# Moving a tile's second layer norm ahead of two halves of the last operands, on three engines' queues

## The chip, the cores and the metric

One core of a Trainium2 chip runs the whole program. The metric is the device time of one execution in microseconds. The kernel before took 1527.48 us, the median of three runs from 1526.88 to 1529.1.

The engines are TensorE (PE in the profile; PEld is its loading of weights), VectorE (DVE), ScalarE (ACT), GpSimd (POOL) and SyncE (SP), which only issues DMAs here. Each runs its own instructions strictly in the order in which the program has them, and they meet through semaphores.

## The reference

An input x of 2 x 4096 tokens of 256 channels passes a time-mixing block and a feed-forward block, each behind a layer norm and with the input added:

```
x = x + attn(layernorm(x))       # mixes with the token before, projects to k, v, r,
                                 # runs the WKV recurrence over time, y = sigmoid(r) * wkv, projects by W_o
x = x + ffn(layernorm(x))

ffn(x):  h = silu(x @ w1.T * s1) * (x @ w2.T * s2)       # 256 -> 1024
         h = gelu(h @ h1.T * sh1)                        # 1024 -> 1024, weights -1, 0, 1
         h = gelu(h @ h2.T * sh2)                        # 1024 -> 1024
         return h @ w3.T * s3                            # 1024 -> 256
```

All arrays are float32. layernorm(x) is (x - mean) / sqrt(var + 1e-5) over the channels.

## The kernel before

**Tiles.** The tokens are taken in 16 tiles of 512 (256 of each sequence). One loop of 15 passes does the feed-forward block of tile i and, in the same pass, the time-mixing block of tile i + 1; the feed-forward block of the last tile stands behind the loop. `NT - 1` is that last tile.

**The two 1024 x 1024 layers** are each done with 7 products of 512 x 512 blocks in place of 8 (`step(i, l, s)` for layer l and product s). Each float32 operand is split into a rounded part and a rest: `hi...` on ACT copies `blocks8` to `op_hi` (rounding it), `lo...` on DVE subtracts `op_hi` from `blocks8` into `op_lo`, and PE multiplies both by the weights. A name as hiG21 or loG21 means the split of the block G21, one of four quarters of the last layer's output (G12, G22, G11, G21) after the gelu. On ACT `g21(i, 1)` is the gelu of that quarter, four instructions.

**The last product**, `last(i, between)`, lines 562 to 591, multiplies the four quarters by w3. PE takes them in the order G12, G22, G11, G21, and waits before each for its `lo`: 16 matmuls each. After G22 it releases `finish(i, 1, 1)` on DVE, which scales one half of the output by s3 into `out_tok` (the tile `mix_v`); after G21 `finish(i, 2, 0)`, the other half. Between G11 and G21 PE calls `between`, which is `transpose_x2` for the next tile: eight transposes of its normalised x1, for which it waits for `act_norm2`, that is for ln2.

**The second layer norm of tile t = i + 1.** ACT copies x1 out of PSUM (`copy_x1`, line 726). DVE computes the statistics (`ln2_statistics`, 1158) and a first guess of the inverse root (`seed`, 1030). POOL refines the guess with three Newton steps (`newton_steps`, 1516): 14 small instructions, each waiting for the one before but for the second, the last giving `offset`. ACT then normalises (`ln2`, line 682: it waits for `pool_rstd`, and is four instructions of line 673). PE transposes; ACT rounds the transposed x2 (`round_x2`), DVE makes its rest (`rest_x2`, 1162), and with both PE can start the gate of the next pass (`gate`, 497).

**What sets the order.** Nothing but the order in which the code is written for each engine: lines 593 to 620 for PE, 908 to 964 for ACT, 1404 to 1466 for DVE, 1569 to 1575 for POOL. POOL's part of a pass is the Newton steps of the first norm, the numerator of the recurrence, the Newton steps of the second norm, and `add_out(i)`, line 1543, the two stores that add the output to what lies in memory, each behind its `finish`.

Of the kernel before, what the change touches and what calls it, by code (L numbers as in the profile page):

```python
# [133 lines left out]
def build(nc, x, vectors, w_mix, w_ffn, s3, out):  # L134
# [26 lines left out]
    with ExitStack() as ctx:  # L161
# [8 lines left out]
        def tally(name, per, unit=1, ahead=1):  # L170
            return Tally(ctx, nc, name, per, unit, ahead)
# [82 lines left out]
        def by_block(ap):  # L254

            return ap.rearrange("p (b d) -> p b d", b=NB)
# [40 lines left out]
        def rounded(copy, a, n):  # L297
# [8 lines left out]
        WHOLE = Mixing(ctx, nc, "", DC, range(n_seq), HALVES, SEG, [BANK[b] for b in (6, 7, 6, 7)], by_block(norm[:]),  # L306
                       Chain(ctx, nc, "dve_chain", 40), Chain(ctx, nc, "pool_chain", 28), ahead=1)
# [28 lines left out]
        dve_seed, pool_rstd = tally("dve_seed", 2), tally("pool_rstd", 2)  # L336
# [329 lines left out]
        def _(act):  # L666
# [4 lines left out]
            def normalise(s, src, done):  # L671
                for b in s.blocks:
                    done.add(act.activation(s.tok[:, b, :], src[:, b, :], ACT.Identity, bias=offset[:, b:b + 1], scale=rstd[:, b:b + 1]))
# [8 lines left out]
            def ln2(s, t):  # L682
                if s is WHOLE:
                    act.wait_ge(pool_rstd.sem, pool_rstd.at(t - 1, 2))
                else:
                    act.wait_ge(first_moments, 2)
                act.wait_ge(s.act_x1.sem, s.act_x1.at(t))
                normalise(s, x1_next, s.act_norm2)
# [90 lines left out]
            def p5(i, l):  # L779
                part(i, l, T1, Z, C22, act_p5)  # L780
# [4 lines left out]
            def gelu(l, block, src, c, m, done):  # L785
                done.add(act.activation(blocks8[:, block, c, :], src, ACT.Gelu, scale=(sh1, sh2)[l][:, m:m + 1]))  # L786
# [16 lines left out]
            def g21(i, l):  # L803
                act.wait_ge(pe_half.sem, pe_half.at(i, 2 * STEPS * (l + 1)))
                for c in range(QC):
                    gelu(l, B21, X[l][:, c * SEG:(c + 1) * SEG], c, QC + c, act_g21)
# [37 lines left out]
            def hiG21(i):  # L844
                act.wait_ge(act_g21.sem, act_g21.at(i))
                hi(B21, ALL, act_hiG21)
# [61 lines left out]
            with act.Fori(0, NT - 1) as i:  # L908
                silu(i, 0)
                silu(i, 1)  # L910
                silu(i, 2)
                silu(i, 3)
                hi01(i, 0)
                silu(i, 4)
                ln1(WHOLE, i + 1)
                silu(i, 5)
                hi01(i, 1)
                silu(i, 6)
                copy_x(WHOLE, i + 1)
                hi45(i, 0)  # L920
                silu(i, 7)
                hi23(i, 0)
                hi45(i, 1)
                copy_kvr(WHOLE, i + 1, [0])
                hi23(i, 1)
                p1(i, 0)
                copy_kvr(WHOLE, i + 1, [1])
                copy_kvr(WHOLE, i + 1, [2])
                g11(i, 0)
                hiB11(i)  # L930
                p5(i, 0)
                copy_kvr(WHOLE, i + 1, [3])
                hi6(i)
                u2(i, 0)
                exp(WHOLE, i + 1, 0)
                exp(WHOLE, i + 1, 1)
                exp(WHOLE, i + 1, 2)
                g12(i, 0)
                g22(i, 0)
                hiB22(i)  # L940
                hiT1(i)
                copy_kvr(WHOLE, i + 1, [4])
                g21(i, 0)
                hiT23(i)
                exp(WHOLE, i + 1, 3)
                p1(i, 1)
                hiB21(i)
                copy_kvr(WHOLE, i + 1, [5])
                exp_r(WHOLE, i + 1)
                p5(i, 1)  # L950
                seed_x(WHOLE, i + 1)
                u2(i, 1)
                g12(i, 1)
                hiG12(i)
                hiT4(i)
                g22(i, 1)
                hiG22(i)
                copy_x1(WHOLE, i + 1)
                g11(i, 1)
                hiG11(i)  # L960
                g21(i, 1)
                hiG21(i)
                ln2(WHOLE, i + 1)
                round_x2(WHOLE, i + 1)
            i = NT - 1
            silu(i, 0)
# [41 lines left out]
        def _(dve):  # L1008
# [21 lines left out]
            def seed(s, t, blocks, done):  # L1030

                b = slice(blocks[0], blocks[-1] + 1)
                h, y = half_var[:, b], rstd[:, b]
                settle(s, t)
                link(s, dve.tensor_scalar(h, moments[:, b, 1], LN_EPS, 0.5, ALU.add, ALU.mult))
                settle(s, t)
                link(s, dve.tensor_scalar(shifted[:, b], h.bitcast(I32), 1, None, ALU.arith_shift_right))
                settle(s, t)
                done(dve.tensor_scalar(y.bitcast(I32), shifted[:, b], -1.0, float(RSQRT_SEED), ALU.mult, ALU.add))  # L1040
# [117 lines left out]
            def ln2_statistics(s, t):  # L1158
                dve.wait_ge(s.act_x1.sem, s.act_x1.at(t))
                statistics(s, t, x1_next)  # L1160
# [112 lines left out]
            def loT4(i):  # L1273
                dve.wait_ge(act_hiT4.sem, act_hiT4.at(i))
                lo(T4, ALL, dve_loT4)

            def loG12(i):
                dve.wait_ge(act_hiG12.sem, act_hiG12.at(i))
                lo(T1, ALL, dve_loG12, B12)
# [5 lines left out]
            def loG11(i):  # L1285
                dve.wait_ge(act_hiG11.sem, act_hiG11.at(i))
                lo(B11, ALL, dve_loG11)

            def loG21(i):
                dve.wait_ge(act_hiG21.sem, act_hiG21.at(i))  # L1290
                lo(B21, ALL, dve_loG21)

            def finish(i, k, j):

                dve.wait_ge(pe_w3.sem, pe_w3.at(i, k))
                dve_fin.add(dve.tensor_tensor(out_tok[:, 2 * j:2 * j + 2, :], Z[:, 2 * D * j:2 * D * (j + 1)].rearrange("p (b d) -> p b d", b=2),
                                              s3_row[:].rearrange("p (a d) -> p a d", a=1).broadcast_to([P, 2, D]), ALU.mult))
# [106 lines left out]
            with dve.Fori(0, NT - 1) as i:  # L1404
                t = i + 1
                dve.wait_ge(ld_x.sem, ld_x.at(t))
                ln1_statistics(WHOLE, t)
                seed(WHOLE, t, WHOLE.blocks, dve_seed.add)
                prod(i, 0)
                prod(i, 1)  # L1410
                t1(i, 0)
                prod(i, 2)
                prod(i, 3)
                lo01(i, 0)
                t1(i, 1)
                prod(i, 4)
                prod(i, 5)
                t23(i, 0)
                lo01(i, 1)
                prod(i, 6)  # L1420
                mix_difference(WHOLE, t)
                mix(WHOLE, t, 0)
                mix(WHOLE, t, 1)
                lo23(i, 0)
                prod(i, 7)
                t23(i, 1)
                lo45(i, 0)
                mix(WHOLE, t, 2)
                lo45(i, 1)
                lo23(i, 1)  # L1430
                t4(i)
                running_max(WHOLE, t, 0)
                running_max(WHOLE, t, 1)
                exponents(WHOLE, t)
                clamps(WHOLE, t)
                lo6(i)
                loB11(i)
                c12(i, 0)
                gain(WHOLE, t)
                c22(i, 0)  # L1440
                t1b(i)
                recurrence(WHOLE, t, 0)
                t23b(i)
                loT1(i)
                recurrence(WHOLE, t, 1)
                loB22(i)
                loT23(i)
                denominator(WHOLE, t)
                loB21(i)
                gated_denominator(WHOLE, t)  # L1450
                invert(WHOLE, t)
                c12(i, 1)
                weigh(WHOLE, t)
                t4b(i)
                c22(i, 1)
                loT4(i)
                loG12(i)
                loG22(i)
                ln2_statistics(WHOLE, t)
                seed(WHOLE, t, WHOLE.blocks, dve_seed.add)  # L1460
                loG11(i)
                loG21(i)
                finish(i, 1, 1)
                rest_x2(WHOLE, t)
                finish(i, 2, 0)
                WHOLE.dve_chain.end_tile()
            i = NT - 1
# [33 lines left out]
            loG12(i)  # L1501
            loG22(i)
            loG11(i)
            loG21(i)
            finish(i, 1, 1)
            finish(i, 2, 0)

# [109 lines left out]
```

## Time and profile before

| | |
|---|---|
| median of three runs | 1527.48 us |
| the profiled execution | 1526.88 us, its span 1525.2 us |
| PE busy | 1484.8 us, 97% |
| PE loading weights | 1324.8 us, 87% |
| DVE busy | 1232.8 us, 81% |
| ACT busy | 1093.4 us, 72% |
| POOL busy | 255.8 us, 17% |
| granted TensorE clock, mean of the span | 0.986 |
| one pass of the loop | 90.37 us, fifteen of them |

The shares say how much each engine does, not which of them sets the time. For that one reads the chain of work that ended last (which engine it runs on) and the list of waits (whether the engine with the most work ever stands still).
### The profile page before, as it was taken

The page shows a single profiled execution, that of the slowest core. Times are in us where ns is not written, and L with a number is a line of the kernel's source. Part 1 is how long each engine was busy: PE and PEld are TensorE (multiplying, and loading weights), DVE is VectorE, ACT ScalarE, POOL GpSimd, SP SyncE. Part 2 cuts the span into 40 slices and gives each one's busy share as a digit, 9 for nine tenths or more (in the row PEclk, how much of TensorE's full clock was granted, in tenths as well). Part 3 has the DMA queues.
Part 4 walks back from the last instruction along what each step waited for, and adds up shares of the span by engine and source line. Part 5 has one row for each costly group of instructions (what it writes and reads, how often), then busy time and mean ns, then how long its engine had stood idle before and what let it go on. Part 6 is the DMA issues. An engine that isn't in the chain of part 4 may idle for free.

```text
span 1525.2 us, 28750 instructions
## 1 busy us (share of the span) xinstructions
PE 1484.8 (97%) x10226; PEld 1324.8 (87%) x10226; DVE 1232.8 (81%) x1595; ACT 1093.4 (72%) x1617; POOL 255.8 (17%) x515
## 2 busy tenths in 40 slices
PE   8499999999999999999999999999999999999997
PEld 5269989898898989989898998989899898998997
DVE  7878787987878888787888878789787878878663
ACT  5858777686867768686776877768686776868664
POOL 0211203112030211204021120301213031120300
PEclk9789999999999999999999999999999999999999
DMA  8957567374665737467474746747565573746663
GB/s 364 370 181 232 142 192 228 110 241 129 203 177 165 244 99 244 117 205 204 141 232 110 237 134 204 216 118 233 136 206 165 178 236 98 249 121 205 179 197 107
DMA packets 95893, 287.78 MB, mean 189 GB/s; under 512 B 9216, under 2 KB 33920, under 8 KB 94848
## 3 DMA queue, kind: packets, MB, share of 16 engines
q1 hardware_dynamic: 87168, 279.11, 56.2%
q0 software_dynamic: 8704, 8.39, 4.7%
q8 instruction: 13, 0.21, 0.1%
q14 instruction: 8, 0.07, 0.0%
HBM read 262.30 MB, written 31.46 MB: 193 GB/s over the span
## 4 chain that ended last, share of the span: by engine, by line
PE 93%; issue 0%; DVE 0%; ACT 0%; POOLq 0%; POOL 0%; DVEq 0%
PE acc L540 28%; PE acc L542 27%; PE att L466 10%; PE acc L514 7%; PE acc L515 7%; PE acc L571 4%; PE acc L573 4%; PE att L476 3%; PE att L445 2%; PE att L515 1%; PE att L514 1%; ACT blocks L786 0%; DVE parts L1236 0%; POOLq L161 0%; DVE op_lo L1193 0%
## 5 line engine op out<-in xcount | busy, mean ns | idle before, releaser
L540 PE MATMUL acc<-op_hi,ring 128*128 128x256 f32 x3584 | 865.2, 286 | 1.4 <-DVE parts L1236 1.4
L542 PE MATMUL acc<-op_lo,ring 128*128 128x256 f32 x3584 | 841.6, 279 | 0.0
L540 PEld LDWEIGHTS acc<-op_hi,ring 128*128 128x128 f32 x3584 | 674.3, 188 | 21.0 <-issue 19.9
L542 PEld LDWEIGHTS acc<-op_lo,ring 128*128 128x128 f32 x3584 | 674.3, 188 | 11.9 <-issue 10.8
L1193 DVE TENSOR_TENSOR op_lo<-blocks,op_hi 128x1024 fp32r<-128x1024 f32 (+1 forms) x272 | 345.9, 1287 | 90.7 <-ACT op_hi L746 88.7
L746 ACT ACTIVATE op_hi<-blocks 128x1024 fp32r<-128x1024 f32 (+1 forms) x272 | 297.4, 1105 | 84.7 <-DVE blocks L1188 81.6
L1538 POOL TENSOR_TENSOR v_sb<-mix_v,v_sb 128x1024 f32<-128x1024 f32 (+1 forms) x17 | 39.0, 2295 | 862.8 <-DVE r_sb L1145 862.8
L514 PE MATMUL acc<-x_hi,w_rnd 128*128 128x512 f32 x448 | 180.3, 402 | 3.0 <-issue 3.0
L515 PE MATMUL acc<-x_lo,w_rnd 128*128 128x512 f32 x448 | 178.4, 398 | 0.0
L786 ACT ACTIVATE blocks<-parts,vec 128x256 f32<-128x256 f32 x256 | 109.2, 497 | 60.9 <-DVE parts L1231 52.6
L786 ACT ACTIVATE blocks<-acc,vec 128x256 f32<-128x256 f32 x256 | 100.3, 475 | 66.8 <-PE acc L542 66.8
L571 PE MATMUL acc<-w_rnd,op_hi 128*128 128x256 f32 x512 | 123.7, 284 | 0.0
L573 PE MATMUL acc<-w_rnd,op_lo 128*128 128x256 f32 x512 | 122.4, 281 | 0.0
L742 ACT ACTIVATE fresh<-acc,vec 128x512 f32<-128x512 f32 x112 | 76.4, 682 | 60.6 <-PE acc L515 60.6
L1179 DVE SCALAR_TENSOR_TENSOR blocks<-acc,vec,fresh 128x512 f32<-128x512 f32 x112 | 82.5, 748 | 35.7 <-PE acc L515 20.1
L1150 DVE RECIPROCAL k_sb<-r_sb 128x512 f32<-128x512 f32 (+1 forms) x34 | 105.2, 3136 | 0.6
L514 PEld LDWEIGHTS acc<-x_hi,w_rnd 128*128 128x128 f32 x448 | 85.0, 190 | 23.8 <-issue 4.6
L515 PEld LDWEIGHTS acc<-x_lo,w_rnd 128*128 128x128 f32 x448 | 85.0, 190 | 19.4
L573 PEld LDWEIGHTS acc<-w_rnd,op_lo 128*128 128x128 f32 x512 | 96.7, 189 | 0.0
L571 PEld LDWEIGHTS acc<-w_rnd,op_hi 128*128 128x128 f32 x512 | 96.3, 188 | 0.0
L768 ACT ACTIVATE parts<-acc 128x1024 f32<-128x1024 f32 x64 | 65.5, 1024 | 36.6 <-PE acc L542 36.6
L1183 DVE TENSOR_TENSOR blocks<-blocks 128x1024 f32<-128x1024 f32 (+1 forms) x80 | 80.5, 1006 | 0.5
(135 smaller groups left out, 1918.4 us busy)
## 6 DMA issues: line engine op xcount, KB each, us to landing
ring<-scratch SPq DMA_DIRECT2D x448, 512.0 KB, 4.2
x_in<-in_x SPq DMA_DIRECT2D x32, 256.0 KB, 4.5
stage<-in_w_ffn SPq DMA_DIRECT2D x4, 2048.0 KB, 22.5
scratch<-stage SPq DMA_DIRECT2D x8, 1024.0 KB, 19.5
out<-x_next SPq DMA_DIRECT2D x32, 256.0 KB, 4.8
out<-mix_v POOLq DMA_DIRECT2D x32, 256.0 KB, 4.4
scratch<-in_w_ffn SPq DMA_DIRECT2D x6, 1024.0 KB, 32.2
w_raw<-in_w_ffn SPq DMA_DIRECT2D x3, 1024.0 KB, 12.6
```

What stands on the lines that cost most here:

```text
L466: mm = pe.matmul(s.banks[KVR_BANK[j]][:, s.cols], wm[:, which, c, e * P:(e + 1) * P], src[:, c, s.cols], start=(c == 0), stop=(c == DC - 1))
L514: pe.matmul(bank[:], w[:, c, m * P:(m + 1) * P], act(x2_hi[:, c, :]), start=(c == 0), stop=False)
L515: mm = pe.matmul(bank[:], w[:, c, m * P:(m + 1) * P], act(x2_lo[:, c, :]), start=False, stop=(c == DC - 1))
L540: pe.matmul(out, act(w), act(op_hi[:, k, c, :]), start=(begins and c == 0 and m % 2 == 0), stop=False, skip_group_check=True)
L542: mm = pe.matmul(out, act(w), act(op_lo[:, k, c, :]), start=False, stop=(c == QC - 1), skip_group_check=True)
L571: pe.matmul(bank, act(op_hi[:, k, c, at:at + P]), w3[:, chunks + c, :], start=(start and c == 0), stop=False, skip_group_check=True)
L573: mm = pe.matmul(bank, act(op_lo[:, k, c, at:at + P]), w3[:, chunks + c, :], start=False, stop=(chunks > 0 and c == QC - 1), skip_group_ch ...
L746: done.add(act.activation(op_hi[:, ks, chunks, :], blocks8[:, src, chunks, :], ACT.Copy))
L786: done.add(act.activation(blocks8[:, block, c, :], src, ACT.Gelu, scale=(sh1, sh2)[l][:, m:m + 1]))
L1150: link(s, dve.reciprocal(k_sb[:, c, s.cols], r_sb[:, c, s.cols]))
L1179: dve_prod.add(dve.scalar_tensor_tensor(dst, by_half(PAIRS[m][1]), s2[:, m:m + 1], by_half(fresh[:, m % 2, :]), ALU.mult, ALU.mult))
L1193: done.add(dve.tensor_tensor(op_lo[:, ks, chunks, :], blocks8[:, src, chunks, :], op_hi[:, ks, chunks, :].bitcast(F32), ALU.subtract))
```

## The change

Nothing is added or left out. On ACT ln2 of the next tile moves ahead of hiG21. On DVE the statistics of the second norm and the seed move ahead of loG12 and loG22, and the first finish moves ahead of loG21, both in the loop and (the finish alone) in the last tile behind it. PE, POOL and SP have the same instructions in the same order.

```diff
@@ ACT, in the loop
                 g11(i, 1)
                 hiG11(i)
                 g21(i, 1)
+                ln2(WHOLE, i + 1)
                 hiG21(i)
-                ln2(WHOLE, i + 1)
                 round_x2(WHOLE, i + 1)
@@ DVE, in the loop
                 t4b(i)
                 c22(i, 1)
                 loT4(i)
+                ln2_statistics(WHOLE, t)
+                seed(WHOLE, t, WHOLE.blocks, dve_seed.add)
                 loG12(i)
                 loG22(i)
-                ln2_statistics(WHOLE, t)
-                seed(WHOLE, t, WHOLE.blocks, dve_seed.add)
                 loG11(i)
+                finish(i, 1, 1)
                 loG21(i)
-                finish(i, 1, 1)
                 rest_x2(WHOLE, t)
                 finish(i, 2, 0)
@@ DVE, the last tile
             loG12(i)
             loG22(i)
             loG11(i)
+            finish(i, 1, 1)
             loG21(i)
-            finish(i, 1, 1)
             finish(i, 2, 0)
```

DVE's queue in the loop, where the statistics begin. L1193 is a `lo`, told apart by the semaphore it waits for (act_hiG12 for loG12); L1024 is the first instruction of the statistics.

```order
 L1236 TENSOR_TENSOR parts<-acc,parts 128x1024 [waits act_p5,pe_half]
 L1193 TENSOR_TENSOR op_lo<-blocks,op_hi 128x1024 [waits act_hiT4]
-L1193 TENSOR_TENSOR op_lo<-blocks,op_hi 128x1024 [waits act_hiG12]
-L1193 TENSOR_TENSOR op_lo<-blocks,op_hi 128x1024 [waits act_hiG22]
 L1159 ISA
 L1024 BN_STATS stats<-x_next 128x6 [waits dve_chain,act_x1]
```

loG12 and loG22 are gone from ahead of the statistics. The next piece is the same queue where the seed ends (L1040); L1296 is a finish and L1165 the rest of x2.

```order
 L1040 TENSOR_SCALAR rstd<-shifted 128x4 [waits dve_chain]
+L1193 TENSOR_TENSOR op_lo<-blocks,op_hi 128x1024 [waits act_hiG12]
+L1193 TENSOR_TENSOR op_lo<-blocks,op_hi 128x1024 [waits act_hiG22]
 L1193 TENSOR_TENSOR op_lo<-blocks,op_hi 128x1024 [waits act_hiG11]
+L1296 TENSOR_TENSOR mix_v<-acc,s_row 128x512 [waits pe_w3]
 L1193 TENSOR_TENSOR op_lo<-blocks,op_hi 128x1024 [waits act_hiG21]
-L1296 TENSOR_TENSOR mix_v<-acc,s_row 128x512 [waits pe_w3]
 L1164 REGISTER_ALU
 L1165 TENSOR_TENSOR x_lo<-att,x_hi 128x512 [waits act_x2] x2
```

Three `lo` instructions now stand in a row behind the seed, and the finish stands between them and loG21. On ACT, at the end of a pass, L786 is a gelu of G21, L746 is hiG21, L673 is ln2 and L736 the rounding of x2:

```order
 L786 ACTIVATE blocks<-acc,vec 128x256 [waits pe_half]
 L786 ACTIVATE blocks<-acc,vec 128x256 x3
-L746 ACTIVATE op_hi<-blocks 128x1024 [waits act_g21]
 L673 ACTIVATE norm<-x_next,offset,rstd 128x256 [waits act_x1,pool_rstd]
 L673 ACTIVATE norm<-x_next,offset,rstd 128x256 x3
+L746 ACTIVATE op_hi<-blocks 128x1024 [waits act_g21]
 L736 ACTIVATE x_hi<-att 128x512 [waits pe_x2T] x2
```

hiG21 now stands behind ln2, and so behind ln2's wait for POOL's `pool_rstd`.

## Rows read from the trace of the kernel before

**Rows 1.** The page, the chain that ended last: share of the span by engine.
```profile
PE 93%; issue 0%; DVE 0%; ACT 0%; POOLq 0%; POOL 0%; DVEq 0%
```

**Rows 2.** Waits of PE from 100 us on: waiter <- releaser: total us, times, longest.
```profile
PE acc L540 <- DVE parts L1236: 1.4, 1, 1.4
```

**Rows 3.** Timeline of PE, `last`: start us, us, engine, line, instruction.
```profile
889.12 0.28 PE L571 MATMUL acc<-w_rnd,op_hi 128*128 128x256 f32 x1
...
892.79 0.28 PE L573 MATMUL acc<-w_rnd,op_lo 128*128 128x256 f32 x1
...
894.80 1.04 PE L445 MATMUL att<-ident,norm 128*128 128x128 f32 x8
895.59 0.36 PE L571 MATMUL acc<-w_rnd,op_hi 128*128 128x256 f32 x1
```

**Rows 4.** Timeline of DVE: statistics, end of seed, loG11, loG21, finish; [idle before <- releaser].
```profile
884.35 1.40 DVE L1024 BATCH_NORM_STATS2 stats<-x_next 128x6 f32<-128x256 f32 x4 [0.39 <-ACT x_next L731]
...
886.76 0.17 DVE L1040 TENSOR_SCALAR rstd<-shifted 128x4 int32<-128x4 int32 x1
888.28 1.27 DVE L1193 TENSOR_TENSOR op_lo<-blocks,op_hi 128x1024 fp32r<-128x1024 f32 x1 [1.35 <-ACT op_hi L746]
892.01 1.23 DVE L1193 TENSOR_TENSOR op_lo<-blocks,op_hi 128x1024 fp32r<-128x1024 f32 x1 [2.46 <-ACT op_hi L746]
893.15 0.68 DVE L1296 TENSOR_TENSOR mix_v<-acc,s_row 128x512 f32<-128x512 f32 x1
```

**Rows 5.** Timeline of ACT: hiG11, gelus of G21, hiG21, ln2.
```profile
887.19 1.06 ACT L746 ACTIVATE op_hi<-blocks 128x1024 fp32r<-128x1024 f32 x1
889.32 1.57 ACT L786 ACTIVATE blocks<-acc,vec 128x256 f32<-128x256 f32 x4 [1.07 <-PE acc L542]
890.92 1.06 ACT L746 ACTIVATE op_hi<-blocks 128x1024 fp32r<-128x1024 f32 x1
891.89 2.06 ACT L673 ACTIVATE norm<-x_next,offset,rstd 128x256 f32<-128x256 f32 x4
```

**Rows 6.** Timeline of POOL: first, seventh and last Newton instruction.
```profile
887.01 0.20 POOL L1520 TENSOR_TENSOR mean_neg<-zeros,moments 128x4 f32<-128x4 f32 x1 [11.16 <-DVE rstd L1040]
...
888.55 1.06 POOL L1524 TENSOR_TENSOR newton<-newton,half_var 128x4 f32<-128x4 f32 x1
...
891.36 0.20 POOL L1530 TENSOR_TENSOR offset<-mean_neg,rstd 128x4 f32<-128x4 f32 x1
```

**Rows 7.** Timeline of DVE in the first pass.
```profile
92.03 0.75 DVE L1179 SCALAR_TENSOR_TENSOR blocks<-acc,vec,fresh 128x512 f32<-128x512 f32 x1 [0.39 <-PE acc L515]
92.70 1.22 DVE L1193 TENSOR_TENSOR op_lo<-blocks,op_hi 128x1024 fp32r<-128x1024 f32 x1
93.84 0.68 DVE L1183 TENSOR_TENSOR blocks<-blocks 128x512 f32<-128x512 f32 x1
```

**Rows 8.** Timeline of POOL beside them.
```profile
92.23 0.20 POOL L1526 TENSOR_TENSOR newton<-three_halves,newton 128x4 f32<-128x4 f32 x1
...
92.78 1.20 POOL L1530 TENSOR_TENSOR offset<-mean_neg,rstd 128x4 f32<-128x4 f32 x1
```

**Rows 9.** The chain in the last tile: start us, us, what.
```profile
1478.95 0.14 issue
...
1509.23 1.58 ACT blocks L786 x4
...
1513.15 0.61 DVE mix_v L1296
...
1514.32 1.20 POOL out L1550
1515.52 3.38 issue
```

**Rows 10.** Two stretches: us, busy us (instructions) by engine, PEclk, DMA share, GB/s.
```profile
79.00:86.90 7.90, 4.98 (x12) 3.93 (x13) 1.00 (x4) 1.97 (x2) 0.00 (x0) 0.50 0.83 255
1477.00:1481.00 4.00, 2.59 (x22) 2.42 (x22) 2.64 (x3) 1.99 (x5) 0.00 (x0) 1.00 0.84 291
```

## The prediction

> **What bounds the kernel now.** I read the page's chain first. It runs on TensorE (PE) for 93% of the span and on every other engine for next to nothing [rows 1]. The list of PE's waits from 100 us on holds one entry, 1.4 us in the last tile [rows 2]. So through the fifteen passes of the loop PE never waits: a pass takes as long as PE has work. A move of DVE or ACT work can gain nothing there. It can only lose, if it makes something late for PE. The question for the rest is which of the moved instructions PE waits for, and by what margin they are early.
>
> I then read the timelines of the four engines around the end of one pass (that near 889 us; in each of the other fourteen passes GpSimd (POOL) shows the same delayed instruction of 1.05 to 1.06 us used below). PE begins `last` at 889.12, starts the last matmul before the first `pe_w3` at 892.79, begins the transposes of the next tile's x2 at 894.80 and the product with B21 at 895.59 [rows 3]. These are the four deadlines: loG12 at 889.12, loG22 sixteen matmuls later (0.118 us each: 31 of them lie between 889.12 and 892.79) at 891.0, ln2 at 894.80, loG21 at 895.59. loG11 is due after 32 matmuls, at 892.9.
>
> Before the change loG21 ends at 893.24 [rows 4] and ln2 at 893.95 [rows 5]: 2.35 and 0.85 us early.
>
> **Part one: the statistics ahead of loG12 and loG22 on DVE.** The statistics begin at 884.35, when ACT's copy of x1 is there, and the seed of the root ends at 886.93 [rows 4]. Both loG12 and loG22 lie ahead of them now and are done by then, and DVE is idle for 0.39 us before the statistics, waiting for ACT's x1. So the statistics don't begin earlier: they wait for x1, and that isn't moved. What changes is what stands behind them. Before, DVE is idle from 886.93 to 888.28, then runs loG11 [rows 4]. After, loG12, loG22 and loG11 run in one row: from 886.96, 1.14 us apart (the distance of two such instructions in a row, 92.70 to 93.84 [rows 7]), so starts at 886.96, 888.10 and 889.24; loG11's operand is ready at 888.25 (887.19 + 1.06 [rows 5]). Their ends, 888.2, 889.3 and 890.5, all meet PE's deadlines, the tightest by 0.9 us. Taken by itself DVE loses nothing here.
>
> POOL does. Its Newton steps, 14 small instructions from 887.01 to 891.56 [rows 6], are released by that seed and so lie exactly beside the three loG. One of them takes 1.06 us in place of 0.20: it starts at 888.55 inside loG11 (888.28, 1.27 us long) and ends with it, at 889.61 [rows 4, 6]. The first pass shows both sides of it: while DVE's product with one input in PSUM runs (92.03), POOL's step at 92.23 takes its 0.20; the step that starts at 92.78, 0.08 after the DVE difference of two SBUF inputs, takes 1.20 and ends at 93.98, 0.06 after that difference ends and in the middle of the next DVE instruction (93.84), which also has two SBUF inputs [rows 7, 8]. So a DVE instruction on two SBUF operands holds POOL's, and between two such in a row one POOL instruction gets through. It ends 1.28 us after the start of the DVE instruction that held it.
>
> Without that hold the 14 steps take 891.56 - 887.01 - 0.86 = 3.69 us, 0.277 from start to start. After the change: the first is held by loG12 and ends at 886.96 + 1.28 = 888.24, the second by loG22, 889.38, the third by loG11, 890.52; eleven are left, 11 x 0.277 = 3.05 us, so the offset is ready at 893.57, against 891.56 before. The finish at 893.10 has one SBUF operand and doesn't hold POOL by the row at 92.03; if it did it would add up to 0.68.
>
> On this point the Trainium skill (SBUF — State Buffer, Who interferes with whom) says that DVE and GpSimd share one pair of ports, that an instruction which has it keeps it to its end, and that which was issued first decides. By that rule the lock is given anew for each instruction, which is the forecast below; a DVE that kept it over the whole row would be the second rival. The rows at 92.78 and 93.84 agree with the rule, but they are one case.
>
> **Part two: ln2 ahead of hiG21 on ACT.** Before, ACT goes from the gelus of G21 (end 890.89) to hiG21 (890.92 to 891.98) and then to the four instructions of ln2, 2.06 us [rows 5]; the offset (891.56) is ready by then and costs nothing. After, ln2 waits for the offset, and hiG21, whose input has been ready since 890.89, stands behind it; behind hiG21 stand x2's rounding on ACT, and on DVE loG21, the rest of x2 and the second finish. Chain, with each step's duration from [rows 4, 5]: ln2 893.61 to 895.67 (0.04 from POOL to ACT, my estimate from the other hand-overs in these rows of 0.03 to 0.04); hiG21 starts 0.09 before that end, as ln2 does now behind hiG21, and ends at 896.64; loG21 896.67 to 897.90; PE 0.14 later, the time between the end of DVE's instruction and the matmul that waited for it in the one stall of the trace [rows 9]: 898.04. PE's deadline was 895.59, so it stands still for 2.45 us in all: some 1.0 for ln2 ahead of the transposes (895.67 and 0.14 against 894.80), the rest for loG21 behind them. Nothing of the next gate is late in turn: x2 is rounded while loG21 runs, and its rest is done by 899.3, before the 16 matmuls behind 898.04 end (899.9). Nothing later in the pass gives time back, since PE waited nowhere.
>
> **Part three: finish(1, 1) ahead of loG21.** In the loop it runs at 893.1 (0.3 after the matmul at 892.79 starts) and is done long before the late loG21: nothing. In the last tile there is no ln2 and hiG21 is not late. G21's gelus begin there at 1509.23 [rows 9], and in the loop 0.20 after `last` does (889.32 against 889.12), so `last` begins at 1509.03, its first sum is there at 1509.03 + 3.67 + 0.3 = 1513.0, and the finish, which now starts when loG21 ends, about 1513.1, can't be earlier by more than 0.1. loG21 in turn starts behind it at about 1513.62 and ends at 1514.85, against a need at 1514.7 (48 matmuls of 0.118 behind 1509.03). With 0.14 to PE that is a stall of 0.3. It is hidden: POOL's second store starts at 1518.90, 3.38 us after the issue of the first (1514.32 and 1.20 long) ends, and in between POOL waits for nothing that the chain shows [rows 9], though the data of the second is there at about 1517.5 (64 matmuls, 0.2, and the finish of 0.68). The end moves with the first store, by 0.06 earlier, my value. Bounds for this part: 0.9 gained (a first store so early that the second waits for its data alone, 0.5 behind 1517.5), and 0.3 lost.
>
> **The sum.** 15 x 2.45 = 36.8 us, less 0.06. The profiled execution took 1526.88 us (span 1525.2 and 1.7 around it), 0.6 below the median of 1527.48. 1526.88 + 36.7 = 1563.6, say 1564, 2.4% slower.
>
> **Rivals.**
> *Not slower: POOL isn't held.* If the moved loG pass POOL by (say the hold is a matter of loG11's own data), the 14 steps take 3.69 from 887.01: the offset is there at 890.70, before the gelus end at 890.89. ln2 runs to 892.97, hiG21 to 893.93, loG21 to 895.20, and PE at 895.33 is in time for 895.59. The time is 1526.8, no change. It decides as long as the offset comes before 891.1. For it: only the slack of 0.26. Against it: one step held in every pass, and three instructions of the very form that held it now stand in a row. Half way to it, with only the hold of today (offset at 891.56), loG21 ends at 895.88 and PE loses 0.42 a pass: 1533.
> *POOL is held throughout.* If POOL gets nothing in until loG11 ends, the first step ends at 890.52 and 13 follow: offset at 894.12, 0.55 later, 3.0 us a pass, 1572. One case speaks against it [rows 7, 8]. If two steps get through at the first gap (the first two don't depend on each other), it is 0.28 less than forecast: 1559.
> *The clock falls.* The two stands of 1.0 and 1.4 us leave PE thin for 3.3 us in each pass. The one stand of 1.4 us in the trace left the granted clock at 1.00 (2.4 GHz); behind the long ones of the start it is 0.50 (1.2 GHz) for 4.98 us of PE's work [rows 10], of which half, 2.5 us, is lost. That in every pass is 15 x 2.5 = 38 us more: 1602. In some passes only: between. For it: two stands close together are something the loop has not had.
> *The change doesn't do what it says:* it does move the instructions, but if some other edge held ln2 before, as POOL's add of the output, the offset would not move; POOL's own order is unchanged and its steps come ahead of that store, so I give this nothing of its own.
>
> **How the numbers follow.** Forecast with one or two steps per gap, 1556 to 1567: 64%. Held throughout, about 1572: 13%. Clock falls in some or all passes, 1570 to 1602: 12%. Half way, 1533: 4%. No hold, 1526.8: 4%. Something cheaper than all (a gain at the end beyond 0.2%, which is 3 us; I see at most 0.9): 1%. The last 2% lie between 1535 and 1555. Range 1550 to 1582: it leaves out the upper half of the clock case (6%) and the cases below (11%). A change of 0.2% is about what a measurement of this kernel can tell from none. Faster 1%, same 5%, slower 94%.
>
> **What would show it.** Right: in the profile after, PE waits in the loop for ACT's norm (about 1.0 us, 15 times) and for DVE's op_lo (about 1.4 us, 15 times); three POOL steps of about 1.1 us a pass, and an offset 6.6 us after its first step's release; ACT idle for some 2.7 us ahead of L673 on POOL's offset; a pass longer by 2.45 us; a granted clock of 1.00 throughout. Wrong: a pass as long as now with ln2 right behind the gelus (no hold), one 3.0 longer with no step done while the three loG run (held throughout), matmuls 0.24 apart behind the stands (clock), or a wait of PE for loG12 at the start of `last`, which would put the loss into part one.

## The result and the profile after

The changed kernel takes 1565.91 us (median of 4 runs, 1562.19 to 1568.16), the kernel before 1527.78 us beside it: a ratio of 1.0244, with a 95% interval of 1.0231 to 1.0255. That is 38 us slower; the forecast was 1564.0. The profiled execution of the changed kernel took 1566.22 us, 39.3 more than the one of before.

The page after (span; busy time of the engines; the chain that ended last, by engine):

```profile
span 1564.5 us, 28750 instructions
...
PE 1496.0 (96%) x10226; PEld 1329.3 (85%) x10226; DVE 1229.2 (79%) x1595; ACT 1091.7 (70%) x1617; POOL 282.5 (18%) x515
...
PE 50%; issue 17%; ACT 13%; POOL 10%; DVE 4%; POOLq 1%; ACTq 0%; DVEq 0%
```

The instructions are as many as before, but the chain has left PE: from 93% [rows 1] to 50%, with ACT, POOL and DVE in the rest. The waits of PE from 100 us on, after (engine, line, what it waited for: us in total, times, longest), say where:

```profile
PE acc L571 <- DVE op_lo L1193: 16.7, 15, 1.1
PE att L445 <- ACT norm L673: 9.5, 15, 0.7
PE acc L540 <- DVE parts L1236: 1.4, 1, 1.4
```

Two of these three are new [rows 2], both fifteen times, at the two places that the prediction named. The totals understate them. They make 26.2 us, or 1.75 a pass, because a wait is counted from the modelled end of the matmul before it. The distance between the starts of matmuls doesn't depend on that. After, in the pass whose `last` begins at 911.87 (start us, us, engine, line, instruction, idle before and its releaser):

```profile
911.87 0.28 PE L571 MATMUL acc<-w_rnd,op_hi 128*128 128x256 f32 x1
...
918.33 1.09 PE L445 MATMUL att<-ident,norm 128*128 128x128 f32 x8 [0.63 <-ACT norm L673]
920.54 0.39 PE L571 MATMUL acc<-w_rnd,op_hi 128*128 128x256 f32 x1 [1.12 <-DVE op_lo L1193]
```

The transposes begin 6.46 behind the start of `last`, against 5.68 [rows 3]: 0.78 late. From them to the product with B21 it is 2.21, against 0.79: 1.42 more. Together PE stands for 2.20 us, where 2.45 were forecast.

What releases PE is followed back through the other engines. DVE, same pass:

```profile
907.10 1.40 DVE L1024 BATCH_NORM_STATS2 stats<-x_next 128x6 f32<-128x256 f32 x4 [3.07 <-ACT x_next L731]
...
909.49 0.17 DVE L1040 TENSOR_SCALAR rstd<-shifted 128x4 int32<-128x4 int32 x1
909.57 3.49 DVE L1193 TENSOR_TENSOR op_lo<-blocks,op_hi 128x1024 fp32r<-128x1024 f32 x3
915.86 0.69 DVE L1296 TENSOR_TENSOR mix_v<-acc,s_row 128x512 f32<-128x512 f32 x1 [2.80 <-PE acc L573]
919.26 1.23 DVE L1193 TENSOR_TENSOR op_lo<-blocks,op_hi 128x1024 fp32r<-128x1024 f32 x1 [2.71 <-ACT op_hi L746]
```

POOL, same pass, the Newton steps:

```profile
909.74 1.10 POOL L1520 TENSOR_TENSOR mean_neg<-zeros,moments 128x4 f32<-128x4 f32 x1 [11.14 <-DVE rstd L1040]
910.80 1.18 POOL L1522 TENSOR_TENSOR newton<-rstd 128x4 f32<-128x4 f32 x1
912.06 1.06 POOL L1524 TENSOR_TENSOR newton<-newton,half_var 128x4 f32<-128x4 f32 x1
913.19 0.20 POOL L1526 TENSOR_TENSOR newton<-three_halves,newton 128x4 f32<-128x4 f32 x1
...
915.97 0.20 POOL L1530 TENSOR_TENSOR offset<-mean_neg,rstd 128x4 f32<-128x4 f32 x1
```

ACT, same pass, the gelus of G21, ln2 and hiG21:

```profile
912.07 1.57 ACT L786 ACTIVATE blocks<-acc,vec 128x256 f32<-128x256 f32 x4 [1.07 <-PE acc L542]
916.20 2.08 ACT L673 ACTIVATE norm<-x_next,offset,rstd 128x256 f32<-128x256 f32 x4 [2.56 <-POOL offset L1530]
918.19 1.04 ACT L746 ACTIVATE op_hi<-blocks 128x1024 fp32r<-128x1024 f32 x1
```

Read together: the statistics still start when x1 is there (3.07 us of idle time ahead of them against 0.39 [rows 4], since two loG no longer fill it). The three loG run in one row of 3.49 us. Each of the first three POOL steps takes 1.1 us in place of 0.20, and the fourth takes 0.20 again as soon as the row is over. The first finish, which reads `acc` in PSUM, began at 915.86, and the last step, at 915.97, took its 0.20 beside it. The offset is ready at 916.17. ACT, which had nothing to wait for ahead of ln2 before [rows 5], stands 2.56 us for it, hiG21 stands behind ln2, loG21 behind hiG21, and PE behind loG21.

**Where 39.3 us are.** Passes were read as the distance from one start of `last` to the next on PE's timeline:

| part | us |
|---|---|
| fifteen passes, 2.20 us of stand each | 33.0 |
| three passes that lose 1.52 us more, in PE's clock | 4.6 |
| the stretch ahead of the first `last` (168.24 against 166.19 us) | 2.05 |
| the tail (15.96 us from the start of the last `last` to the end of the span, against 16.17) | -0.2 |

The four make 39.45, against the 39.3 measured. Before, every pass takes 90.37 us. After, they take 92.56, except the first (92.68) and three of 94.08, which follow the starts of `last` at 260.92, 725.24 and 1189.55. What is longer in them shows in windows around the product with B21 (us; busy us and instructions of PE, PEld, DVE, ACT, POOL; granted clock; DMA share; GB/s), after:

```profile
263.90:269.58 5.68, 3.94 (x33) 3.51 (x31) 1.97 (x3) 4.32 (x8) 2.19 (x6) 1.00 0.88 232
269.58:272.76 3.18, 3.18 (x17) 3.18 (x17) 1.15 (x2) 0.95 (x1) 0.00 (x0) 0.58 0.21 33
```

and in PE's timeline there:

```profile
271.69 0.41 PE L573 MATMUL acc<-w_rnd,op_lo 128*128 128x256 f32 x1
271.90 0.41 PE L571 MATMUL acc<-w_rnd,op_hi 128*128 128x256 f32 x1
```

Over the two stands the granted clock is 1.00, and behind the second it averages 0.58: PE is at the lower of its two levels, 1.2 GHz. The matmuls are 0.21 us apart in place of 0.12, so this stretch takes 3.18 us where the other passes need 2.00.

The 2.05 us ahead of the loop are a wait before the first gate matmul, in a part of the program that the change leaves as it was. Chain of before, then chain of after (start us, us, what):

```profile
79.14 2.77 issue
81.92 0.79 PE acc L514
```

```profile
78.54 5.28 issue
83.82 0.79 PE acc L514
```

In the other profiled runs below, with the change or without it, the first `last` begins anywhere from 166.1 to 167.9 us. When the changed kernel was profiled a second time (`after_again`, below) it began at 166.12. So this part is one execution's, and not the change's. The tail, too, is anything from 15.5 to 16.3 us long in the twelve profiles, so its 0.2 can't be put down to the change.

### The profile page after: what moved, and what is told of

Its sections match the earlier page's. It is cut to its first block, busy times and chain, and to the rows that moved or that the text cites. A ratio compares the mean times of both kernels' runs of the same rounds, so it can differ in the third digit from the quotient of the medians.

```text
span 1564.5 us, 28750 instructions
## 1 busy us (share of the span) xinstructions
PE 1496.0 (96%) x10226; PEld 1329.3 (85%) x10226; DVE 1229.2 (79%) x1595; ACT 1091.7 (70%) x1617; POOL 282.5 (18%) x515
## 4 chain that ended last, share of the span: by engine, by line
PE 50%; issue 17%; ACT 13%; POOL 10%; DVE 4%; POOLq 1%; ACTq 0%; DVEq 0%
PE acc L540 13%; PE acc L542 12%; PE acc L514 7%; PE acc L515 7%; PE att L466 7%; ACT op_hi L746 3%; ACT blocks L786 3%; POOL fresh L1541 2%; POOL norm L1539 2%; ACT norm L673 2%; POOL newton L1522 1%; PE acc L571 1%; POOL newton L1524 1%; DVE parts L1236 1%; ACT L712 1%
## 5 line engine op out<-in xcount | busy, mean ns | idle before, releaser
L1193 DVE TENSOR_TENSOR op_lo<-blocks,op_hi 128x1024 fp32r<-128x1024 f32 (+1 forms) x272 | 343.8, 1283 | 68.0 <-ACT op_hi L746 65.9
L746 ACT ACTIVATE op_hi<-blocks 128x1024 fp32r<-128x1024 f32 (+1 forms) x272 | 297.1, 1104 | 83.8 <-DVE blocks L1188 81.2
L786 ACT ACTIVATE blocks<-parts,vec 128x256 f32<-128x256 f32 x256 | 109.2, 497 | 60.9 <-DVE parts L1231 52.6
L786 ACT ACTIVATE blocks<-acc,vec 128x256 f32<-128x256 f32 x256 | 100.6, 476 | 66.7 <-PE acc L542 66.7
L571 PE MATMUL acc<-w_rnd,op_hi 128*128 128x256 f32 x512 | 127.6, 289 | 16.8 <-DVE op_lo L1193 16.7
L573 PE MATMUL acc<-w_rnd,op_lo 128*128 128x256 f32 x512 | 126.1, 286 | 0.0
```

The source lines that it names most:

```text
L571: pe.matmul(bank, act(op_hi[:, k, c, at:at + P]), w3[:, chunks + c, :], start=(start and c == 0), stop=False, skip_group_check=True)
L573: mm = pe.matmul(bank, act(op_lo[:, k, c, at:at + P]), w3[:, chunks + c, :], start=False, stop=(chunks > 0 and c == QC - 1), skip_group_ch ...
L746: done.add(act.activation(op_hi[:, ks, chunks, :], blocks8[:, src, chunks, :], ACT.Copy))
L1193: done.add(dve.tensor_tensor(op_lo[:, ks, chunks, :], blocks8[:, src, chunks, :], op_hi[:, ks, chunks, :].bitcast(F32), ALU.subtract))
```

## Experiments

The theory: the moved loG hold POOL's steps, and the late offset holds ln2 and what ACT queues behind it. Against it stood that the loss is ACT's new order by itself, and that it is DVE's work standing closer together, with POOL only a witness. Later a question was added: what the clock does.

**Each part alone.** Three runs, each of the kernel before with one part of the change.

`ln2_alone`:

```diff
                 g21(i, 1)
-                hiG21(i)
                 ln2(WHOLE, i + 1)
+                hiG21(i)
```

> Of the three moves only ln2 ahead of hiG21; DVE as in the kernel before. Times below count from the start of `last` in a pass. Theory (PE waits for POOL's offset by way of ln2, hiG21 and loG21, and the offset is late because three loG stand beside the Newton steps): here only loG11 does, so the offset is there at 2.44 as before, ln2 runs 2.47 to 4.53, hiG21 to 5.50, loG21 to 6.76, and PE, due at 6.47, loses 0.3 to 0.4 a pass: 1532 to 1534 us, no stand ahead of the transposes, and no fall of the clock. Rival A (the ACT order by itself is what costs, whatever the offset does): most of the 38 us, 1555 or more. Rival B (the cost is in DVE's queue alone): 1527.5.

Measured: 1534.02 us, ratio 1.0044 (1.0028 to 1.0061). A pass takes 90.70, which is 0.33 longer, all of it behind the transposes. ACT, and the one POOL step that is held (of the pass of [rows 3]):

```profile
894.52 2.08 ACT L673 ACTIVATE norm<-x_next,offset,rstd 128x256 f32<-128x256 f32 x4 [0.70 <-POOL offset L1530]
```

```profile
891.49 1.06 POOL L1524 TENSOR_TENSOR newton<-newton,half_var 128x4 f32<-128x4 f32 x1
```

ACT's order by itself, with the offset where it was, costs 6 us of the 38. It is the prediction's "half way" case, found near where it was worked out (1533, with 0.42 a pass in place of 0.33).

`stats_alone`:

```diff
                 loT4(i)
-                loG12(i)
-                loG22(i)
                 ln2_statistics(WHOLE, t)
                 seed(WHOLE, t, WHOLE.blocks, dve_seed.add)
+                loG12(i)
+                loG22(i)
                 loG11(i)
```

> Of the three moves only the statistics and the seed ahead of loG12 and loG22; ACT keeps hiG21 ahead of ln2. Theory: the offset comes at 4.3 after the start of `last` in place of 2.44, ln2 ends at 6.4, the transposes stand for 0.78, and loG21 is in time, so 0.78 a pass, 11.7 us: 1539. The first stand of the two is there alone, and with one short stand the clock should not fall (with the three falls of the changed kernel it would be 1544). Rival A (ACT order alone costs): 1527.5. Rival C (the late loG12 or loG22 stop PE at the start of `last`): a wait of PE there, and no wait for ACT's norm.

Measured: 1555.09 us, ratio 1.018 (1.0163 to 1.0197). The expectation was 16 us short. A pass takes 92.20 and has one stand, of 1.78 us ahead of the transposes. POOL, then DVE beside it:

```profile
908.12 1.19 POOL L1522 TENSOR_TENSOR newton<-rstd 128x4 f32<-128x4 f32 x1
...
910.22 0.20 POOL L1530 TENSOR_TENSOR offset<-mean_neg,rstd 128x4 f32<-128x4 f32 x1
```

```profile
908.03 1.22 DVE L1193 TENSOR_TENSOR op_lo<-blocks,op_hi 128x1024 fp32r<-128x1024 f32 x1 [1.71 <-ACT op_hi L746]
```

What had been overlooked: with hiG21 at its old place, loG21 is on time, and then it falls into the steps itself and holds a fourth. The offset comes 5.3 us behind the start of `last`, against 4.30 in the changed kernel. 1.78 + 0.05 behind the transposes, fifteen times, is 27.5 us against the 27.2 measured. So the size was missed by the very mechanism under test: one DVE difference more beside the steps, one step of 0.20 us more that takes 1.2.

`finish_alone`, here in the loop; the last tile has the same move:

```diff
-                loG21(i)
                 finish(i, 1, 1)
+                loG21(i)
```

> Of the three moves only finish(1, 1) ahead of loG21, in the loop and in the last tile. Theory: nothing in the loop (the finish waits for PE until 4.0 after the start of `last`, loG21 then ends at 5.8, due at 6.47), and 0.1 to 0.2 us less at the end: 1527.3, the same as before. Rival (loG21 behind a finish that waits makes PE wait): 0.1 or more a pass, visible as a wait of PE for DVE's op_lo, 1529 or more.

Measured: 1526.97 us, ratio 0.9996 (0.9987 to 1.0006); passes of 90.37. `no_finish`, the changed kernel with this part undone, is the other side of it:

> The change without the finish's move: statistics ahead of loG12 and loG22, and ln2 ahead of hiG21. The first finish stands behind loG21 and so comes 4.5 us later in a pass, and the rest of x2 behind it. Theory: three loG beside the steps, stands of 0.78 and 1.42 as in the changed kernel; x2's rest ends 0.2 before PE needs it: 1565 to 1567, the same as the changed kernel. If that margin is gone, a wait of PE for x2's rest at the start of the gate, up to 0.3 a pass, 1570.

Measured: 1564.88 us, ratio 1.025 (1.0233 to 1.0267). Part three is worth nothing that can be measured.

**A shorter chain of steps in the same order.** `one_step` is the changed kernel with one Newton iteration for ln2:

```diff
-                for step in range(NEWTON_STEPS):
+                for step in range(NEWTON_STEPS if k == 1 else 1):
```

> The whole change, with one Newton step in place of three for the second norm of the tiles in the loop, so the root is less exact: eight POOL instructions of 0.277 us less. Nothing moves on ACT, DVE or PE. Theory: three of the six instructions left are held as before, the offset is there at 2.1 after the start of `last` in place of 4.30, ln2 ends at 4.2, loG21 at 6.4, PE is in time by a hair: the whole loss goes, 1527 to 1530, and no fall of the clock. Rivals A and C (order on ACT, or DVE's crowd, costs by itself): the time stays at 1566, since neither order is touched.

Measured: 1527.09 us, ratio 0.9998 (0.9988 to 1.0007); passes of 90.37. POOL's last step and ACT's ln2:

```profile
891.48 0.20 POOL L1530 TENSOR_TENSOR offset<-mean_neg,rstd 128x4 f32<-128x4 f32 x1
```

```profile
891.72 2.08 ACT L673 ACTIVATE norm<-x_next,offset,rstd 128x256 f32<-128x256 f32 x4 [0.34 <-POOL offset L1530]
```

DVE and ACT do all that they do in the changed kernel, in the same order; the first three steps are held as there (1.10, 1.18 and 1.06 us), the offset comes 2.08 behind the start of `last`, and the 38 us are gone. As an account of the 38 us both rivals fall by this run, for neither depends on how many steps POOL has.

**The steps off POOL.** `steps_on_dve` keeps ACT's new order and the finish, and does the statistics, the nine Newton instructions and the offset on DVE, behind loG22. The diff shows DVE's order alone:

```diff
                 loT4(i)
-                ln2_statistics(WHOLE, t)
-                seed(WHOLE, t, WHOLE.blocks, dve_seed.add)
                 loG12(i)
                 loG22(i)
+                ln2_statistics(WHOLE, t)
+                newton_dve(WHOLE, t)
                 loG11(i)
```

> ln2 ahead of hiG21 and finish ahead of loG21 as in the change; loG12 and loG22 ahead of the statistics as before; and the Newton steps of the second norm in the loop are done by DVE itself, ten instructions of 0.16 (0.20 apart, as it does them for the first tile) in place of POOL's 14. Theory: DVE has the offset 2.0 after the seed, at 0.2 ahead of the start of `last`; ln2 follows the gelus at 1.8, ends at 3.9, hiG21 at 4.8, loG21 at 6.1, due at 6.47: no stand, 1527.5, the same as before. Rival A (the ACT order costs by itself even with an early offset): 1532 or more. Rival (DVE, with 2 us more a pass in this place, makes loG11 late): a wait of PE at the third quarter.

Measured: 1527.5 us, ratio 1.0002 (0.9992 to 1.0011). The offset on DVE, then ln2 on ACT:

```profile
890.48 0.16 DVE L1068 SCALAR_TENSOR_TENSOR offset<-moments,rstd 128x4 f32<-128x4 f32 x1
```

```profile
892.46 2.08 ACT L673 ACTIVATE norm<-x_next,offset,rstd 128x256 f32<-128x256 f32 x4
```

ln2 stands right behind the gelus and waits for nothing, and no time is lost with ACT's new order. None is gained either, since PE was the bound.

**One loG fewer in the row.** `two_in_row` is the changed kernel with loG12 ahead of the statistics again:

```diff
                 loT4(i)
+                loG12(i)
                 ln2_statistics(WHOLE, t)
                 seed(WHOLE, t, WHOLE.blocks, dve_seed.add)
-                loG12(i)
                 loG22(i)
```

> The whole change, but loG12 stays ahead of the statistics, so that two loG (G22, G11) stand in a row behind the seed in place of three. Theory (each loG beside the Newton steps holds one of them, about 1.0 us with the gaps counted): the second step still slips through between the two, the third is held by loG11 until 0.45 after the start of `last`, eleven are left, so the offset is there at 3.5 in place of 4.30; ln2 to 5.6, hiG21 to 6.6, loG21 to 7.8, PE due at 6.47: 1.4 a pass, no stand ahead of the transposes: 1548 to 1549, and 1.5 more for each fall of the clock. Rival (DVE holds POOL over the whole row, whatever its length): about 0.5 later, 1556. Rival (the loss comes from the place of the statistics, not from how many loG stand beside the steps): 1566.

Measured: 1548.3 us, ratio 1.0139 (1.0122 to 1.0156). DVE's two loG, then POOL (`last` begins at 901.23 here):

```profile
898.92 1.22 DVE L1193 TENSOR_TENSOR op_lo<-blocks,op_hi 128x1024 fp32r<-128x1024 f32 x1
900.39 1.23 DVE L1193 TENSOR_TENSOR op_lo<-blocks,op_hi 128x1024 fp32r<-128x1024 f32 x1 [0.25 <-ACT op_hi L746]
```

```profile
899.09 1.10 POOL L1520 TENSOR_TENSOR mean_neg<-zeros,moments 128x4 f32<-128x4 f32 x1 [11.14 <-DVE rstd L1040]
900.15 0.20 POOL L1522 TENSOR_TENSOR newton<-rstd 128x4 f32<-128x4 f32 x1
900.42 1.25 POOL L1524 TENSOR_TENSOR newton<-newton,half_var 128x4 f32<-128x4 f32 x1
...
904.53 0.20 POOL L1530 TENSOR_TENSOR offset<-mean_neg,rstd 128x4 f32<-128x4 f32 x1
```

Two loG, two held steps, and an offset at 3.50 behind `last`. The two loG aren't quite in a row: the second waits 0.25 us for hiG11, and the second step, at 900.15, runs in that idle time. A pass takes 91.77, 1.40 longer than before, and 15 times that is 21.0 of the 21.5 us measured. The Trainium skill (SBUF — State Buffer, Who interferes with whom) says that the instruction which was issued first keeps the shared ports for the whole of itself. The rows of the changed kernel, with three loG in a row, agree, for a step gets in between each two of them; the step at 900.15 says nothing on it, since DVE was idle. The count of held steps followed the count of DVE differences beside them each time: one in `ln2_alone`, two here, three in the changed kernel, four in `stats_alone`.

**The clock.** The parts alone cost 6.2 and 27.2 us, 33 in all, and the two together 38 (`no_finish`). Per pass they hardly differ, 0.33 + 1.84 against 2.20, which is in part chance, as `stats_alone` has a held step more. What is over is the long passes, and none of the kernels with a single large stand has any: all passes are within 0.1 us of each other from the second on in `two_in_row` (one stand of 1.40) and in `stats_alone` (one of 1.78). The changed kernel has two stands, 0.78 and 1.42, with the transposes between them. `filled` gives PE three matmuls on data that nobody reads in the second one:

```diff
-                    last(i, lambda: transpose_x2(WHOLE, i + 1))
+                    last(i, lambda: (transpose_x2(WHOLE, i + 1), keep_warm(3, w_k, BANK[0])))
```

> The whole change, and PE does three more matmuls of the identity (128x512, some 0.43 apart, 1.3 in all) between the transposes and the wait for loG21, into a bank that nobody reads before it is begun anew. They lie in the stand of 1.4 us. Theory (three of the fifteen passes of the changed kernel lose 1.5 us each to a clock at half speed that follows the two stands): the pass stays at 92.56 and the longer ones of 94.08 are gone, 1561 to 1562, granted clock 1.00 from the second pass on. Rival (the falls have another cause, since they come every fifth pass): three long passes as before, 1566.

Measured: 1578.22 us, ratio 1.0335 (1.0318 to 1.0353), 12 us above after, where less was expected. PE:

```profile
924.65 2.74 PE L442 MATMUL acc<-wm,ident 128*128 128x512 f32 x6
...
926.82 0.68 PE L571 MATMUL acc<-w_rnd,op_hi 128*128 128x256 f32 x1
```

The filling was too large. Each of the three makes two records, and all take 2.74 us where the stand had room for 1.42, so a pass takes 93.76, 1.20 more. But from the second on no pass is longer than another. `filled_less` has one such matmul in place of three, and `after_again` is the changed kernel once more, beside it.

> As the run before with the fill, but one matmul of the identity in place of three, since each took 0.86 us and not the 0.43 that I had sized it by (a 128x512 float32 matmul has two records in the trace), so that three overran the stand of 1.4 by 1.2 us a pass. One fits. Theory (three passes lose 1.5 us each to the half clock behind the stands): passes of 92.56 throughout, 4.6 us less than the changed kernel run beside it, 1561 against 1565. Rival (the falls have another cause): three long passes of 94.1 and no difference.

> The changed kernel itself, beside the one above on the same chip, to see whether the long passes come again and in which places. Theory: 1565 to 1566, three passes of 94.08, five passes apart.

Measured: `filled_less` 1560.5 us, ratio 1.0218 (1.0204 to 1.0232); `after_again` 1565.69 us, ratio 1.0252 (1.0238 to 1.0266). PE in `filled_less`:

```profile
915.10 1.02 PE L442 MATMUL acc<-wm,ident 128*128 128x512 f32 x2
...
916.38 0.38 PE L571 MATMUL acc<-w_rnd,op_hi 128*128 128x256 f32 x1 [0.26 <-DVE op_lo L1193]
```

Spans and clocks of the two, `filled_less` first:

```profile
core 0: 1559.3 us, clock 0.987
```

```profile
core 0: 1564.1 us, clock 0.983
```

With the filling every pass takes 92.57. Without it they take 92.57 too, but three take 94.10 and the last stand of the loop also has its slow stretch: four falls, 1.5 us each. So the 5.2 us between their medians are the clock's: three falls would make 4.6, four 6.1. Where it is kept up, the change costs 1560.5 - 1527.64 = 32.9 us, which is 15 x 2.20 = 33.0. The profile of `after_again` closes without a start to put right: 33.0 + 4 x 1.5 - 0.2 = 38.8 against 1565.8 - 1526.88 = 38.9.

How often the clock falls isn't fixed for a kernel. Of the 39 executions of the changed kernel that were timed with the result, the four with a mean granted clock of 0.986 took 1562.2 to 1563.0 us, and the 25 with 0.983 took 1564.0 to 1568.2.

What no run separates is whether the second stand brings the fall or the sum of the two: none of the kernels has a single stand of 2.2 us.

## Why the prediction was right or wrong

*The bound, and that nothing can be gained:* right. `finish_alone`, `one_step` and `steps_on_dve` all move work on DVE, ACT or POOL without making it late for PE, and all three are within 0.1% of before.

*Part one, the statistics don't start earlier and three loG hold three steps:* right, one for one. A step that is held takes 1.06 to 1.18 us and ends with its loG. The offset comes 4.30 behind `last`, not 4.45. The row of three started 0.09 before the seed's end and not 0.03 behind it; the rest of the 0.15 is 0.01 in the row and 0.02 in where the seed ends. From the end of the third step to the offset it was 3.05 us (913.12 to 916.17), as forecast. That the finish wouldn't hold POOL is right too.

*Part two, ln2 and hiG21 late, two stands:* right in its places and order, too large in its size. Besides those 0.15, the hand-over from DVE to PE took 0.05 (loG21 ends at 920.49, the matmul starts at 920.54), where 0.14 was taken from a stall of another kind [rows 9]. In all 2.20 a pass in place of 2.45: 33.0 us and not 36.8. The stand ahead of the transposes was 0.78 (1.0 forecast), the one behind 1.42 (1.4 forecast).

*Part three:* right. In the tail the first store was issued 5.24 us behind the start of `last`, against 5.29, so 0.05 earlier, where 0.06 was taken. PE stood 0.18 us for loG21 there, where 0.3 was taken, and that stayed hidden. Chain of after (`last` begins at 1548.57):

```profile
1552.55 0.70 DVE mix_v L1296
1553.29 0.52 issue
1553.81 1.20 POOL out L1550
1555.01 3.41 issue
```

The prediction took the 3.38 us between the end of the first store's issue and the second store as fixed. Over the twelve profiles this gap is 3.3 to 3.7 us, and in each of them the second store starts 0.26 us after the first has landed. So the gap goes with that landing and isn't a fixed distance, though its size held here.

*The clock:* wrong. The forecast has "a granted clock of 1.00 throughout" and gave a fall in some or all passes 12%. It fell in three of fifteen passes, and in four of the second profile. The step that failed is the judgment that two stands would do as the one of 1.4 us had done in the trace of before [rows 10]. The rival that said so was right that the clock could fall, and its price of 2.5 us a fall was too high, for each cost 1.5. Whether it is the second stand or 2.2 us of standing in all, where there had been 1.4, stays open.

*The time:* 1564.0 against 1565.91, and this closeness is in part luck. The sum was 3.8 us too large in the stand, and lacked 4.6 to 6 us of clock. In the profiled execution 2 us of the start come on top, which have nothing to do with the change. What happened is the forecast's mechanism with the clock rival, in some passes, on top of it.

*The other rivals:* POOL not held (1526.8) fell with the three steps of 1.1 us. Held throughout (1572) fell with the steps that end inside the row, and two steps per gap (1559) with the same rows: 910.80 and 912.06 are each held anew. The "half way" case is not the changed kernel, but `ln2_alone` is exactly it.

*Still open:* why the clock falls at every fourth or fifth pass and not at every one (behind passes 1, 6 and 11, counted from 0, in the first profile and in `no_finish`, 1, 5, 10 and 14 in the second profile). The stands are equal in all passes, and no run separates what else differs. Nor was it tried what makes the start differ by 2 us from run to run.

## What to carry to other kernels

Before an instruction is moved ahead on an engine's queue, look at what it waits for: if that comes later than the instruction that it passes, everything behind it becomes late, and here, on an engine that is 72% busy, that reached the bound. The other half is to look at what runs beside a chain of small POOL instructions. Each DVE instruction on two SBUF operands, 1.22 us long here, cost such a chain about 1 us, five times what the step itself takes. Count them, and also those that will land there if another part of the change is left out. And read a stall by the starts of the matmuls, and the clock behind it, not by the list of waits alone: the list had 26 us of a loss of 38.

## What the runs showed of the hardware

- One POOL instruction gets through between two DVE instructions of two SBUF operands in a row. It is charged the length of the next DVE instruction (1.10, 1.18, 1.06 us for what takes 0.20), and DVE isn't slowed: three in 3.49 us, 1.14 apart as in [rows 7]. Where DVE was idle for 0.25 us between two of them, a second step ran in that time at its full speed (`two_in_row`: 900.15, 0.20 us).
- One stand of PE of 1.40 or 1.78 us in each pass left its granted clock alone in fifteen passes of fifteen. Two stands of 0.78 and 1.42 us with the transposes between them brought it to 1.2 GHz in three or four of fifteen, 1.5 us each. About 1.0 us of matmuls in the second stand kept it up.
- In the last tile the second store that POOL issues starts 0.26 us after the first has landed, in all twelve profiles, 3.3 to 3.7 us behind the end of the first one's issue, though its data is there earlier. In the loop a second store doesn't wait for that: in `ln2_alone` it starts at 902.49, 1.13 us behind the end of the first one's issue, and the first lands at 904.75. Why the last tile differs, no run shows.
